# Fused post-norm attention and gated FFN block: the whole kernel rewritten in units of one head by 512 queries

**Profile.** One profiled execution on the slowest core, in us unless ns is written; L12 is line 12 of the kernel. 1 busy time (PEld: TensorE's weight loads), 2 busy tenths in 40 slices (PEclk: granted clock), 3 DMA queues, 4 the chain that ended last, 5 costly groups with the idle time before them and its releaser, 6 DMA issues.

```text
span 6605.4 us, 68606 instructions; the slowest of 8 cores (6588.0 to 6605.4 us)
## 1 busy us (share of the span) xinstructions
PE 4670.5 (71%) x15170; PEld 1234.7 (19%) x15252; DVE 3408.8 (52%) x3706; ACT 4762.6 (72%) x5797; POOL 837.6 (13%) x1540
## 2 busy tenths in 40 slices
PE   3687887767777777777777677777767777775544
PEld 0232335521111111111111111111111111111212
DVE  2112122356666665666666566666656666665342
ACT  0333435779999986999999599999959999993111
POOL 2234443210000000000000000000000000000111
PEclk7899996555555556555555655555565555556777
DMA  6223223421111111111111111111111111111211
GB/s 215 91 57 94 83 84 105 120 59 30 31 31 32 32 36 38 31 31 31 31 32 41 33 32 32 30 32 32 35 39 32 32 32 30 32 32 31 67 61 64
DMA packets 182632, 332.78 MB, mean 50 GB/s; under 512 B 37354, under 2 KB 119274, under 8 KB 182260
## 3 DMA queue, kind: packets, MB, share of 16 engines
q0 software_dynamic: 73664, 185.17, 9.1%
q1 hardware_dynamic: 108596, 143.22, 7.9%
HBM read 277.39 MB, written 50.86 MB: 50 GB/s over the span
## 4 chain that ended last, share of the span: by engine, by line
ACT 48%; PE 18%; DVE 13%; issue 12%; DMA 5%; POOL 3%; ACTq 0%; DVEq 0%; SPq 0%; POOLq 0%
ACT tbf L862 35%; ACT ebf L865 11%; DVE wbf L979 5%; PE pr_ps L1290 3%; POOL vd L512 3%; PE o_ps L963 2%; PE st_ps L931 2%; PE ktp L531 2%; DMA ktd<-ktev 2%; DMA vd<-vev 2%; DVE dinvb L996 1%; PE o_ps L967 1%; PE pp L1089 1%; PE pjp L479 1%; PE ktp L564 1%
## 5 line engine op out<-in xcount | busy, mean ns | idle before, releaser
L979 DVE SCALAR_TENSOR_TENSOR wbf<-tbf,ebf 128x1024 bf16<-128x1024 bf16 (+1 forms) x2560 | 2591.7, 1013 | 1811.2 <-ACT ebf L865 1741.7
L862 ACT ACTIVATE tbf<-st_ps,mubc 128x1024 bf16<-128x1024 f32 (+1 forms) x2560 | 2949.0, 1152 | 346.0 <-PE st_ps L935 213.7
L865 ACT ACTIVATE ebf<-st_ps,ln2b 128x1024 bf16<-128x1024 f32 (+1 forms) x2560 | 2957.1, 1155 | 0.0
L963 PE MATMUL o_ps<-wbf,vbx 128*65 128x512 bf16 (+1 forms) x2560 | 1326.4, 518 | 1142.8 <-DVE wbf L979 1107.9
L967 PE MATMUL o_ps<-wbf,vbx 128*65 128x512 bf16 (+1 forms) x2560 | 1376.5, 538 | 0.0
L931 PE MATMUL st_ps<-qt_sb,ktb 64*128 64x512 bf16 (+1 forms) x2560 | 1298.7, 510 | 82.2 <-ACT ebf L865 74.0
L935 PE MATMUL st_ps<-qt_sb,ktb 64*128 64x512 bf16 (+1 forms) x2560 | 1314.2, 516 | 0.0
L895 POOL DMA_DIRECT2D ktb<-ktd x640 | 343.1, 536 | 4355.5 <-PE st_ps L935 4278.8
L963 PEld LDWEIGHTS o_ps<-wbf,vbx 128*65 128x65 bf16 x2560 | 334.2, 131 | 2214.1 <-issue 2185.3
L931 PEld LDWEIGHTS st_ps<-qt_sb,ktb 64*128 64x128 bf16 x2560 | 253.6, 100 | 1702.5 <-issue 1677.5
L501 DVE CAST vev<-pjp 128x512 bf16<-128x512 f32 x128 | 88.5, 691 | 641.1 <-PE pjp L483 483.9
(11 more groups left out here) (192 smaller groups left out, 2430.6 us busy)
## 6 DMA issues: line engine op xcount, KB each, us to landing
vbx<-vd SPq DMA_DIRECT2D x640, 132.0 KB, 2.1
ktb<-ktd POOLq DMA_DIRECT2D x640, 128.0 KB, 2.3
xg<-xkv SPq DMA_DIRECT2D x64, 512.0 KB, 7.2
vd<-vev POOLq DMA_DIRECT2D x512, 33.0 KB, 4.3
ktd<-ktev POOLq DMA_DIRECT2D x128, 128.0 KB, 2.1
woh_sb<-wos POOLq DMA_DIRECT2D x80, 128.0 KB, 2.7
xq<-xkv SPq DMA_DIRECT2D x16, 512.0 KB, 5.8
wch<-wrs POOLq DMA_DIRECT2D x32, 256.0 KB, 3.1
```

The lines of the kernel that those rows point to most:

```text
L862: ac.inc(s.activation(tbuf[k % WBUF][:].rearrange("p (h w) -> p h w", h=2)[:, :, 0:W], srcv, AF.Tanh, bias=mubc[:], scale=0.5))
L865: a2.inc(s.activation(ebuf[k % WBUF][:].rearrange("p (h w) -> p h w", h=2)[:, :, 0:W], srcv, AF.Exp, bias=ln2b[:], scale=1.0))
L963: tn.matmul(o_ps[par][0][0:65, 0:W], vb[c2 % 4][:, 132 * j:132 * j + 65], wbuf[k2 % WBUF][:, 0:W], start=(k2 == 0), stop=(k2 == KS - 1))
L979: s1.inc(v.scalar_tensor_tensor(vw(wbuf[k % WBUF][:]), vw(tbuf[k % WBUF][:]), 1.0, vw(ebuf[k % WBUF][:]), op0=AX.add, op1=AX.mult))
```

**Timings so far.**

| what | value |
|---|---|
| time, median of 3 runs (range) | 6581.24 us (6579.97 to 6585.23) |
| span of the profiled execution, slowest core (fastest) | 6605.4 us (6588.0) |
| first and last tanh of the attention start at | 1043.7 and 5994.3 us |
| PE busy | 4670.5 us, 71% |
| DVE busy | 3408.8 us, 52% |
| ACT busy | 4762.6 us, 72% |
| POOL busy | 837.6 us, 13% |
| chain that ended last, largest shares | ACT 48% (tanh L862 35%, exp L865 11%), PE 18%, DVE 13%, issue 12% |
| DMA | 332.78 MB, mean 50 GB/s |

**Computes.**

```python
x = layernorm_eps1e6(sequence) * ln_gamma + ln_beta       # sequence: (2, 8192, 1024)
q, k, v = split_heads(x @ Wq.T + bq), split_heads(x @ Wk.T + bk), split_heads(x @ Wv.T + bv)  # 16 heads of 64
scores = einsum('bhqd,bhkd->bhqk', q, k) / 8
scores = sigmoid(scores - mu) * exp(scores)
scores = scores / sum(scores, axis=-1, keepdims=True)
x = layernorm(sequence + merge_heads(einsum('bhqk,bhkd->bhqd', scores, v)) @ Wo.T + bo)

x_prev = x shifted by one token
xr, xk = mu_r * x + (1 - mu_r) * x_prev, mu_k * x + (1 - mu_k) * x_prev
out = sigmoid(xr @ W_r.T) * (square(relu(xk @ W_k.T)) @ W_v.T)
return layernorm(x + out)
```

**Modification.** Nothing of the old body is kept. A plan made on the host lists *pieces*: one head, 512 queries and a run of key blocks of 128. Their 4,096 score banks (16 heads x 4 query tiles x 64 key blocks) are laid in one row, three to a step, so a step has three score matmuls, one tanh and one exp over 128x1536, an addition of 1 in place, a tensor_tensor product, and three value matmuls; 1,366 steps in all. K^T has three more rows per head, which add -mu, so the score matmuls contract 67 rows and no two share the array. The pieces of heads 0 to 3 are cut by key blocks, so that the first step needs only the first 512 tokens; partial outputs are added in SBUF. All the rest (layer norm, transposes, projections, the extra token, the output projection and the FFN of a query tile whose heads are done) is cut into *fills* of eight matmuls in two halves. The plan puts at most one half in a step, between the scores of step k and the values of step k-3, as long as there are steps, and the last query tile's rest behind them. The extra token gets a path of its own with 16 heads in one matmul. Layer norms use bn_stats and a Newton square root, so ACT keeps one table. Weights are converted by the DMA that loads them, and the FFN works with tokens on the partitions.

```diff
-                                s.wait_ge(m1.sem, m1B_ + k + 1)
-                                s.wait_ge(s1.sem, max(0, s1B_ + k - WBUF + 1))
-                                sgl = 1024 * (k % 2)
-                                srcv = st_ps[:, sgl:sgl + 1024].rearrange(
-                                    "p (h w) -> p h w", h=2)[:, :, 0:W]
-                                ac.inc(s.activation(
-                                    tbuf[k % WBUF][:].rearrange("p (h w) -> p h w", h=2)[:, :, 0:W],
-                                    srcv, AF.Tanh, bias=mubc[:], scale=0.5))
-                                a2.inc(s.activation(
-                                    ebuf[k % WBUF][:].rearrange("p (h w) -> p h w", h=2)[:, :, 0:W],
-                                    srcv, AF.Exp, bias=ln2b[:], scale=1.0))
-
...
-                                s1.inc(v.scalar_tensor_tensor(
-                                    vw(wbuf[k % WBUF][:]), vw(tbuf[k % WBUF][:]), 1.0,
-                                    vw(ebuf[k % WBUF][:]), op0=AX.add, op1=AX.mult))
...
+    def make_pieces(self):
+        for g in range(4):
+            for h in range(4):
+                for c in range(g):
+                    self.add_piece(h, c, 4 * g, 4, 1)
+                self.add_piece(h, g, 0, 4 * g + 4, 0)
+        self.qend = [len(self.pieces)]
+        for blk0, n, part in ((16, 8, 1), (24, 8, 1), (32, 16, 1), (48, 16, 2)):
+            for h in range(4):
+                for c in range(QC):
+                    self.add_piece(h, c, blk0, n, part)
+            if blk0 != 16:
+                self.qend.append(len(self.pieces))
+        self.end1 = len(self.pieces)
+        order = []
+        for p in range(2, 8):
+            for h in (2 * p, 2 * p + 1):
+                for c in range(3 if p < 4 else 2):
+                    order.append((h, c))
+        for h in range(8, 16):
+            order.append((h, 2))
+        for h in range(4, 16):
+            order.append((h, 3))
+        for h, c in order:
+            self.add_piece(h, c, 0, 64, 3)
...
+        f = Fill(len(self.fills), kind, a, steps, bank, self.on_bank.get(bank, -1))
+        self.on_bank[bank] = f.i
+        self.fills.append(f)
+        self.fid[(kind,) + a] = f.i
+        for s in range(steps):
+            if not pack and not tail:
+                while w < self.NT and self.ends[w] and self.ends[w][0] >= self.end1:
+                    w += 1
+            f.wins.append(w)
+            self.pe[w].append((f.i, s))
+            if not pack and not tail:
+                w += 1
+        self.cur = f.wins[-1]
+        self.ev[self.cur].append(f.i)
+
+        return self.cur
...
+    kq = sb("kq", [128, NKV, 2048], BF16)
+    vq = sb("vq", [128, NKV, 16, 66], BF16)
+    tt = sb("tt", [128, RT, 1536], BF16)
+    ew = sb("ew", [128, RT, 1536], BF16)
...
+    ps = [E(nc.psum_tensor(f"ps{i}", [128, 1536], F32)) for i in range(2)]
+    ops = E(nc.psum_tensor("ops", [128, 512], F32))
+    xps = E(nc.psum_tensor("xps", [128, 512], F32))
...
+    def pe_scores(e, k, qa):
+        if k == 0:
+            pe.wait_ge(s_ini, 4)
+            pe.wait_ge(s_mu, 1)
+            pe.wait_ge(s_xd, P.npro)
+        if k >= 2:
+            pe.wait_ge(s_e, k - 1)
...
+            qs = P.q_of[pi]
+            rhs = qb[0:67, qs, :] if qs < 8 else qa[0:67, qs - 8, :]
+            mm = e.matmul(ps[k % 2][:, 512 * j:512 * j + 512],
+                          kq[0:67, kv_slot(p, b), 128 * (b % 16):128 * (b % 16) + 128],
+                          rhs, start=True, stop=True)
+        mm.then_inc(s_s, 1)
+
+    def pe_values(e, k):
+        pe.wait_ge(s_w, k + 1)
+        for j, bi in enumerate(P.tile(k)):
+            pi, b = P.banks[bi]
+            p = P.pieces[pi]
+            if b == p.blk0:
+                pe.wait_ge(s_oe, pi)
+            if pi < P.end1:
+                pe.wait_ge(s_xd, fno("V", 0, b // 4, b % 4 // 2) + 1)
+            mm = e.matmul(ops[0:65, :], vq[:, kv_slot(p, b), b % 16, 0:65],
+                          ew[:, k % RT, 512 * j:512 * j + 512],
+                          start=(b == p.blk0), stop=(b == p.blk0 + p.n - 1))
+            if b == p.blk0 + p.n - 1:
+                mm.then_inc(s_o, 1)
...
+    def dve_piece(v, pi):
+        p = P.pieces[pi]
+        dve.wait_ge(s_o, pi + 1)
+        if p.part == 3:
+            n = P.qn[pi]
+            dve.wait_ge(s_ost[n % 4], 16 * (n // 4))
+            v.tensor_copy(ost[:, n % 4, :], ops[0:65, :]).then_inc(s_oe, 1)
+        elif p.part == 0:
+            v.tensor_copy(part[:, 4 * p.h + p.c, :], ops[0:65, :]).then_inc(s_oe, 1)
+        else:
+            prev = max(o.i for o in P.pieces[:pi] if (o.h, o.c) == (p.h, p.c))
+            dve.wait_ge(s_oe, prev + 1)
+            v.tensor_tensor(part[:, 4 * p.h + p.c, :], part[:, 4 * p.h + p.c, :], ops[0:65, :],
+                            AX.add).then_inc(s_oe, 1)
+
+    def dve_one_more(v, k):
+
+        n = 512 * len(P.tile(k))
+        dve.wait_ge(s_t, k + 1)
+        v.tensor_scalar(tt[:, k % RT, 0:n], tt[:, k % RT, 0:n], 1.0, None, AX.add).then_inc(s_t1, 1)
+
+    def dve_weights(v, k):
+
+        n = 512 * len(P.tile(k))
+        dve.wait_ge(s_e, k + 1)
+        dve.wait_ge(s_t1, k + 1)
+        v.tensor_tensor(ew[:, k % RT, 0:n], tt[:, k % RT, 0:n], ew[:, k % RT, 0:n],
+                        AX.mult).then_inc(s_w, 1)
...
+    def act_tile(e, k):
+        n = 512 * len(P.tile(k))
+        act.wait_ge(s_s, k + 1)
+        e.activation(tt[:, k % RT, 0:n], ps[k % 2][:, 0:n], AF.Tanh, scale=0.5).then_inc(s_t, 1)
+        e.activation(ew[:, k % RT, 0:n], ps[k % 2][:, 0:n], AF.Exp).then_inc(s_e, 1)
...
+    def stage(k0, k1, pe_fill, dve_fill, dve_misc, act_misc, pool_jobs, sp_jobs):
+
+
+        @blk.tensor
+        def _(e):
+            pe.e = e
+            for k in range(k0, k1):
+                if k < NT:
+                    pe_scores(e, k, qa)
+                for fi, s in P.pe[k]:
+                    if s == 0:
+                        fill_begin(P.fills[fi])
+                    pe_fill(e, P.fills[fi], s)
+                if 3 <= k < NT + 3:
+                    pe_values(e, k - 3)
+
+        @blk.scalar
+        def _(e):
+            act.e = e
+            for k in range(k0, k1):
+                if k < NT:
+                    act_tile(e, k)
...
-                        pend = plan_tail(prev, acB=ac0 + 2)
+            dve.e = v
+            for k in range(k0, k1):
+                if 2 <= k < NT + 2:
+                    dve_weights(v, k - 2)
+                for fi in P.ev[k]:
+                    dve_fill(v, P.fills[fi])
+                if 1 <= k < NT + 1:
+                    dve_one_more(v, k - 1)
+                for pi in P.ends[k]:
+                    dve_piece(v, pi)
+                dve_misc(v, k)
...
+    stage(0, P.w1, pe_a, dve_a, dve_misc_a, none, pool_a, sp_a)
...
+    stage(P.w1, P.wA, pe_s, dve_s, dve_misc_s, act_s, pool_a, sp_s)
```

More of the change, by code:

```diff
@@ L9 @@
 BF16 = mybir.dt.bfloat16
+I32 = mybir.dt.int32
 AX = mybir.AluOpType
 AF = mybir.ActivationFunctionType
-LN2 = float(np.log(2.0))
+AXL = mybir.AxisListType
 D = 1024
 NB = 8
[L16 to L39, removed]
@@ new lines, with __init__, wait_ge @@
+S = 8192
+TOKQ = 2048
+H = 16
+NG = 16
+QC = 4
+NKV = 8
+RT = 4
+MAGIC = 0x5F3759DF
+HG = ((0, 6), (6, 5), (11, 5))
+class Eng:
+    def __init__(self):
+        self.e = None
+        self.seen = {}
+    def wait_ge(self, sem, val):
+        if val > self.seen.get(sem.name, 0):
+            self.e.wait_ge(sem, val)
+            self.seen[sem.name] = val
+class Piece:
+    def __init__(self, i, h, c, blk0, n, part, bank0):
+        self.i, self.h, self.c, self.blk0, self.n = i, h, c, blk0, n
+        self.part = part
+        self.bank0 = bank0
+        self.tile0 = bank0 // 3
+        self.tile1 = (bank0 + n - 1) // 3
@@ new lines, in _, with none @@
+        @blk.gpsimd
+        def _(e):
+            pool.e = e
+            for k in range(k0, k1):
+                pool_jobs(e, k)
+        @blk.sync
+        def _(e):
+            sp.e = e
+            for k in range(k0, k1):
+                sp_jobs(e, k)
+                sp_units(e, k)
+    def none(e, k):
+        return None
+    stage(0, P.w1, pe_a, dve_a, dve_misc_a, none, pool_a, sp_a)
+    A1.close()
+    A2 = ExitStack()
+    sc = sb("sc", [16, 2048], F32, A2)
+    s1t = sb("s1t", [128, 64, H], F32, A2)
@@ new lines, in build, with first_stage_over @@
+    pta, pea = sb("pta", [128, 64 * H], BF16, A2), sb("pea", [128, 64 * H], BF16, A2)
+    w1 = sb("w1", [128, 64, H], BF16, A2)
+    v1 = sb("v1", [128, 3, 6, 4, 66], BF16, A2)
+    dmk = sb("dmk", [16, H, 66], F32, A2)
+    dt1 = sb("dt1", [16, 6, 66], F32, A2)
+    o1 = sb("o1", [16, 3, 66], F32, A2)
+    o2, a1, r1 = sb("o2", [16, 66], F32, A2), sb("a1", [16, 64], F32, A2), sb("r1", [16, 1], F32, A2)
+    def first_stage_over(e):
+        e.wait_ge(s_oe, P.end1)
+        for c in range(QC):
+            e.wait_ge(s_op[c], 64)
+        e.wait_ge(s_xd, fno("q1", 1) + 1)
```

(180 more changed lines are left out.)

2523 lines of the change are left out of this document (1135 added, 1388 removed), and 6 rows, old and new, of tables (P, TAILSEQ).

**Effect.** Run time went down by 34.9%.

The rewritten kernel takes 4297.58 us (median of 3 runs, 4272.48 to 4320.77) against 6581.24 before: a ratio of 0.6513, with a 95% interval of 0.6486 to 0.6540. In the run of 4320.77 us the cores of one die had a lower granted clock, 0.75 in place of 0.86, and the ratio is of the other runs. The times of the experiments are compared by such ratios to the kernel before, run beside them on the same chip; a difference of 0.01 is 66 us.

A forecast was written before the change was run, and what follows sets the result against it. ACT was taken as the bound: 1,366 steps at 3,880 us, with about 50 us ahead and 180 behind, make 4,110; TensorE's slow steps add 130 and output-bank copies 60, for 4,300 us, between 4,080 and 4,850.

The forecast's parts named there:

- ACT sets the pace, and a tanh or exp over 1,536 columns takes 1.42 us: Attention steps: 0.84 of 1.00 us grows with columns, so tanh and exp take 2.84 us, 1,366 steps 3,880 us.
- Outside the steps stay 50 us ahead of the attention and 180 behind it: Around the attention: first 512 tokens, about 50 us; last query tile's layer norms and FFN, about 180 us.
- TensorE at 1.2 GHz in a tenth of the steps that carry fills costs 130 us: Attention: of about 950 steps with half a fill, a tenth run 1.4 us over ACT's pace, costing 130 us.
- The copies out of the single output bank cost 60 us: Piece ends: next value matmul waits on the output bank's copy, 0.3 us for each of some 200, 60 us.
- 190 us of loss on the attention: Attention: 130 us for steps at TensorE's slow clock and 60 us for copies out of the output bank.
- DVE at the old pace would bound the kernel, near 5,500 us: Attention: product and addition up to 3.7 us a step; with evacuations DVE ends near 5,500 us; no chance of its own.
- The strongest way to a slower kernel: Whole kernel: TensorE at 1.2 GHz throughout, DVE's passes at old pace, waits add up, about 6,700 us; slower: chance 0.02.

**Why the prediction was right, and where its sum was wrong.**

**The main cause.** In the two traces the span fell by 2,335 us. 989 are from ahead of the first tanh (1,044 us to 54), 466 from behind the last exp's start (610 to 144), and 320 from the query tile of width one, which is no longer there. The remaining 558 are from the attention of the four wide query tiles (4,631 to 4,073). So the main cause is overlap: projections, layer norms and FFN, which had stretches of their own in which ACT was busy for 324 of 1,043 and 76 of 609 us, now run between the steps of an attention that ACT bounds, and that is 1,455 of the 2,335 us. That work hardly uses ACT any more: beside the tanh and exp of the steps ACT is busy for some 40 us in the whole new kernel. The price lies inside the attention. Against ACT's own pace it loses 250 us up to 1,000 us and 35 from there to 2,500, while the projections run, and 156 behind that. For the part behind the attention a run shows it: with the output projection and FFN of three of the four query tiles put back behind the last step the kernel took 4,716 us, 416 more. For the projections it is read from the two traces alone; no run put them back in front. The second cause is ACT's pace: tanh and exp took 2.00 us for 1,024 columns each before and take 2.66 for 1,536 after, 4,096 and 3,634 us in all. That is 462 of the 558; the other 96 are fewer waits.

**Forecast: ACT sets the pace, and a tanh or exp over 1,536 columns takes 1.42 us.** That ACT sets it was right. The size was wrong: 1.33 us, so 3,634 us in place of 3,880. The step that failed took the 0.16 us between two 2-column instructions for a fixed part that stays. More than half of it belonged to the bias tensors in SBUF that the old tanh and exp read, and the new ones have none; the bias tensors stood in the diff and were passed over. With a bias tensor of zeros put back the start distance was 1.42 us, as forecast, and the kernel took 154 us more. The rest of the fixed part is 0.05 us: with every tanh and exp cut into 1,024 and 512 columns the kernel took only 86 us more. So the better pace has two sources, which share the fixed part. With the bias tensors kept, the wider step alone brings 4,096 starts of 1.00 us down to 2,732 of 1.42, 216 us, which is what was forecast, and dropping them brings another 246. Counted the other way round, dropping them first brings a start over 1,024 columns to 0.90 us, 410 us in all, and the wider step then only 52. Both are estimates from the start distances; no run had steps of 1,024 columns. The Trainium skill, "ScalarE: Activation LUTs", section "What ACT_TABLE_LOAD costs", gives 0.833 ns a column and about 93 ns for each [128, 1] pointer operand; the runs agree (0.83 ns and 0.09 us).

**Forecast: Outside the steps stay 50 us ahead of the attention and 180 behind it.** The trace has 54 and 144. The mechanism and nearly the size were right.

**Forecast: TensorE at 1.2 GHz in a tenth of the steps that carry fills costs 130 us.** The mechanism was right, the size too large. The clock rose as argued, from a mean of 0.60 to 0.85. In the trace there are 67 steps in which TensorE was busy nearly throughout at the lower clock and the next tanh came late, for example one with ten matmuls in 3.64 us at 0.50, where ACT needs 2.66. They are 48 us over ACT's pace in all, 0.7 us each, where the forecast had 95 steps of 1.4 us: the next scores are made while ACT works on the step before, so part of a late step is taken up. This is read from the trace; no run took TensorE's work away. Over long stretches the clock did not bound the kernel: from 1,000 to 2,000 us it was 0.95 to 0.98 and ACT missed 11 of 1,000 us, and from 3,900 us on, without fills, it was 0.69 and ACT was busy for 147 of 150 us.

**Forecast: The copies out of the single output bank cost 60 us.** The mechanism was right, the size too small. The forecast had some 200 pieces at 0.3 us each. With TensorE's wait for the copy left out for the first 104 of the 152 pieces (the output is then no longer the attention's) the kernel took 101 us less, about 1 us a piece; some 30 us of DVE's own time went with it. These pieces are short, 4 to 16 key blocks, and the copy waits in DVE's order behind the projections' evacuations and the layer norms.

**What had no term.** The prediction put 190 us of loss on the attention; the trace has 441. Beside the 101 of the output bank it has one stop of 59 us, when four weight conversions fill the DMA engines while TensorE waits for tokens; with these spread out the stop went, one of 34 us came back where two of them still stood together, and the kernel took 48 us less. 132 us are what the output projection and FFN of three query tiles take from the attention, since it was shorter by that when they were put behind it. That leaves some 150 us, about 100 of them ahead of 1,000 us. 37 of them are the slow steps ahead of 2,500 us (the other 11 of the 48 lie in the stretch of the 132), and the rest was not taken apart.

**Two errors that met.** The forecast was 4,300 us and the time 4,298, and that the two are so near is luck: 246 us too much for the pace stood against 251 us too little for the losses, and 36 too much behind the attention, less 4 too little ahead of it, against the 27 by which the profiled execution is below the median of the timed ones. The two large ones are not independent: with the bias tensor put back ACT needed 246 us more, and 85 came back as shorter waits. A sum that hits can still have its terms wrong. What was right is the shape of it: ACT as the bound, the work beside the attention hidden, and losses to TensorE's order on top.

**Rival: DVE at the old pace would bound the kernel, near 5,500 us.** This rival's rate was wrong: it charged the addition and the product at the old product's pace each, 3.7 us a step, and they took 1.54. But the faster form was hardly needed either. With the single old instruction (1.77 us) put back the kernel took 4,315 us, no difference beyond the intervals, since DVE still had room in a step of 2.66 us. The strongest way to a slower kernel (TensorE at 1.2 GHz throughout with DVE at the old pace) had neither condition met: the clock's mean was 0.85.

**What to carry to other kernels.**

Find the stretches where the engine that bounds the kernel is idle, and cut the work that fills them into pieces small enough to stand between its steps: that gave over 60% of this gain. A faster form of the product on an engine with room gave next to nothing, and a wider step gives only what the fixed part of an instruction is worth, much with a bias tensor and little without. Compare the operands of the bounding instruction before and after, not only its width: a bias tensor read 2,732 times cost 154 us here, and a whole extra instruction for each of them 86. When work is packed like this, look for the single resource that short units hand over (here one PSUM bank, waited on in TensorE's fixed order) and for bulk transfers that start together in the middle.

**What the runs showed of the hardware that was not expected.**

- A [128, 1] bias tensor costs 0.09 us for each tanh or exp (1.42 against 1.33 us from start to start), and one more instruction of ACT only 0.05 us or less.
- The tensor_tensor product is slowed while POOL works on SBUF. Timeline after, DVE, while one POOL tensor_scalar after the other runs from 594.69 to 603.6 us:

```profile
594.42 0.96 DVE L1056 TENSOR_TENSOR ew<-tt,ew 128x1536 bf16<-128x1536 bf16 x1
595.30 0.55 DVE L1049 TENSOR_SCALAR tt<-tt 128x1536 bf16<-128x1536 bf16 x1
595.95 1.68 DVE L1056 TENSOR_TENSOR ew<-tt,ew 128x1536 bf16<-128x1536 bf16 x1
597.56 0.55 DVE L1049 TENSOR_SCALAR tt<-tt 128x1536 bf16<-128x1536 bf16 x1
```

  The second product takes 1.68 us in place of 0.96, and the addition, with one tensor operand, stays at 0.55. Up to 1,100 us the 37 products that lie wholly in POOL's work take 1.50 us in the mean and the 248 clear of it 0.95; of 47 additions in it 40 keep their 0.55 us and 7 take 0.70 to 1.25. The Trainium skill, "SBUF — State Buffer", section "Who interferes with whom", says that a DVE instruction with two SBUF inputs contends with a GpSimd instruction that reads SBUF; the products agree.
- Four transfers that convert float32 to bf16 from DRAM to DRAM, issued together at 887 us, kept all DMA engines busy until 984 us at 110 to 120 GB/s for most of it, and loads issued on the other queue meanwhile landed 60 us later.
